# A Mamba layer's two-half scan: late half's convolution and dt moved ahead of the first scan, gates by tanh

### Which function is being tuned?

```python
mod = (_silu(L0_c) @ L0_wmod).reshape(1, 6, 1, -1)      # shift, 1+scale and gates of both sublayers
ga = (2 * (ga >= 0) - 1) * jnp.maximum(jnp.abs(ga), 0.25)
h = _layernorm(x) * (1 + ca) + sa
# mixer: E = 512 channels, N = 16 states, K = 4 taps, R = 128
proj = jnp.einsum('blh,eh->ble', h, in_proj_w)
h, gate = jnp.split(proj, 2, axis=-1)
h = jax.nn.silu(conv1d(h, conv_w) + conv_b)              # causal, by channel
dt, Bp, Cp = jnp.split(jnp.einsum('ble,pe->blp', h, x_proj_w), [R, R + N], axis=-1)
dt = jax.nn.softplus(jnp.einsum('blr,er->ble', dt, dt_proj_w) + dt_proj_b)
dA = jnp.exp(dt[..., None] * -jnp.exp(A_log))
dBu = (dt * h)[..., None] * Bp[:, :, None, :]
# scan over the tokens: s = s * dA_t + dBu_t
y = jnp.einsum('lben,bln->ble', states, Cp) + h * D
y = y * jax.nn.silu(gate)
x = x + ga * jnp.einsum('ble,he->blh', y, out_proj_w)
```

### Which lines change?

The late half's input projection, convolution, silu, dt projection and softplus come ahead of the first scan. Its B, C and u follow between the first tiles. The gates' silu(g) is written as 0.5 * g * (1 + tanh(g / 2)): tanh on ScalarE into the gate tile, the product from PSUM on VectorE, 0.5 in the product with y. No table is loaded between the tiles. Each chunk of the gate uses PSUM bank 7. The twelve modulation columns are made in the late half, one a tile from tile 110 on, and their weights are fetched after the early half's last exponential into a part of dt. GpSimd clamps the gates and multiplies the weights by them in steps 17 to 20 instead of 4 to 7. x is laid out by partition on the host, so that its loads are contiguous. exp(A_log) is made later in the prologue.

```diff
--- before.py
+++ after.py
@@ -46,20 +46,18 @@
 ON_DVE = 2, 0, 2
 LN_EPS, RMS_EPS = 1e-5, 1e-6
 CAP = 15.0
-BLOCK_A, BLOCK_B = 13, 37
-LATE_IN = 1, 2, 3, 4
-LATE_CONV = 3, 5, 7, 9
-EARLY_GATE = 8, 10, 12, 13
-GATES = 16
-LATE_X = 21
-LATE_DT = 27, 29, 31, 33
-LATE_BC, LATE_C = 36, 42
-COLUMNS = 45, 46, 47
-LATE_U = 50, 52, 54, 56
-LATE_GATE = 66, 69, 72, 75
-EARLY_Y = 82, 85, 88, 91
+LATE_BC = 8
+SKIP = 3, 6, 9, 12
+LATE_C = 14
+GATES = 17
+EARLY_GATE = 20, 24, 28, 32
+LATE_U = 40, 44, 48, 52
+LATE_GATE = 66, 70, 74, 78
+EARLY_Y = 83, 86, 89, 92
 EARLY_OUT = 95, 96, 103, 104
 X_TILES = 100, 108
+COLUMNS = 110
+U_BANKS = 4, 7, 6, 7
 
 ALU = mybir.AluOpType
 ACT = mybir.ActivationFunctionType
@@ -143,7 +141,7 @@
         u = sbt(mixer, "u", [P, 2, HT])
 
 
-        wcol2 = [a[:, HC:HC + 3, :].rearrange("p c e -> p (c e)") for a in (uT, gate)]
+        wcol2 = [dt_[:, 0:3, 0:HT], uT[:, 0:3, :]]
         wgate0 = [a[:, TC - 1, :] for a in (uT, gate)]
         c_sb = xn[0:NS, 0:HC, :].rearrange("p c d -> p (c d)")
         dtr = xn[:, HC:HC + 2, :].rearrange("p c d -> p (c d)")
@@ -257,7 +255,7 @@
             return ps[0:rows, b:b + n, :].rearrange("p b f -> p (b f)")
 
 
-        DT_BANKS = (4, 7, 6, 5)
+        DT_BANKS = (4, 7, 6, 5), (2, 3, 0, 2)
         OUT_BANKS = (7, 7, 0, 2)
         STEPS = NH * NS
         TILES = STEPS * EC
...
@@ -452,20 +449,17 @@
                 sp.dma_start(dst, d[name]).then_inc(s[signal], 16)
 
 
-            xv = d["x"].rearrange("(c p) f -> p c f", p=P)
-            sp.dma_start(x[:, 0:HC, :], xv[:, 0:HC, :]).then_inc(s["ld_x0"], 16)
+            sp.dma_start(x[:, 0:HC, :], d["x"][:, 0:HC, :]).then_inc(s["ld_x0"], 16)
             load(ident[:], "ident", "ld_ident")
             load(wcol0[:], "wcol0", "ld_mod0")
             load(small0[:], "small0", "ld_small")
             sp.dma_start(win[:, :, 0:E], d["win"][:, :, 0:E]).then_inc(s["ld_win"], 16)
-            sp.dma_start(x[:, HC:TC, :], xv[:, HC:TC, :]).then_inc(s["ld_x1"], 16)
+            sp.dma_start(x[:, HC:TC, :], d["x"][:, HC:TC, :]).then_inc(s["ld_x1"], 16)
             load(wx, "wx", "ld_mix")
             load(wdt, "wdt", "ld_mix")
             sp.dma_start(win[:, :, E:], d["win"][:, :, E:]).then_inc(s["ld_wing"], 16)
             for k in range(KC):
                 sp.dma_start(wgate0[k], d["wgate"][0][:, k, :]).then_inc(s["ld_mod"], 16)
-            for k in range(KC):
-                sp.dma_start(wcol2[k], d["wcol2"][:, k, :]).then_inc(s["ld_col"], 16)
             load(wo0[:], "wo0", "ld_ffn0")
             load(wf0[:], "wf0", "ld_ffn0")
             load(wlb[:], "wlb", "ld_ffn0")
@@ -493,7 +487,13 @@
                 spread_c(k)
             store_c(1)
 
-            for k in range(NS, NS + 8):
+            for k in range(NS, NS + 4):
+                spread_c(k)
+            sp.wait_ge(s["dA_ready"], NS * EC)
+            sp.wait_ge(s["sw_ready"], NS - 2)
+            for k in range(KC):
+                sp.dma_start(wcol2[k], d["wcol2"][:, k, :].rearrange("p (j e) -> p j e", j=3)).then_inc(s["ld_col"], 16)
+            for k in range(NS + 4, NS + 8):
                 spread_c(k)
             sp.wait_ge(s["in_mm"], NH * EC + TC)
             sp.wait_ge(s["dt_mm"], NH * EC)
@@ -535,13 +535,10 @@
                     mm(ps[:, b, :], zero16[:, 0:P], zero16[:, :], start=alone, stop=alone)
 
 
-            def mod_columns(b, w, n0, n, layer, first):
-                for i in range(n0, n0 + n):
-                    for f in range(KC):
-                        lo, col = i * D + f * P, i * KC + f
-                        for k in range(KC):
-                            last = mm(ps[:, b, col:col + 1], w[k][:, lo:lo + P], scs[:, layer, k:k + 1],
-                                      start=k == 0, stop=k == KC - 1)
+            def mod_column(b, w, n, layer, col):
+                for k in range(KC):
+                    last = mm(ps[:, b, col:col + 1], w[k][:, n * P:(n + 1) * P], scs[:, layer, k:k + 1],
+                              start=k == 0, stop=k == KC - 1)
                 return last
 
 
@@ -567,12 +564,16 @@
                 last.then_inc(s["ln_T"], 1)
 
             pe.wait_ge(s["constants_set"], 4)
-            keep_warm(20, 0)
+            keep_warm(14, 0)
             pe.wait_ge(s["c_silu"], 1)
             pe.wait_ge(s["ld_mod0"], 16)
-            mod_columns(7, [wcol0[:, k, :] for k in range(KC)], 0, 2, 0, 0).then_inc(s["mod_mm"], 1)
+            for n in range(2 * KC):
+                last = mod_column(7, [wcol0[:, k, :] for k in range(KC)], n, 0, n)
+            last.then_inc(s["mod_mm"], 1)
+            keep_warm(2, 0)
             pe.wait_ge(s["ld_ident"], 16)
             ln_transpose(0, 0, 0)
+            keep_warm(3, 4)
 
 
             def in_proj(th, j, b):
@@ -592,6 +593,7 @@
             pe.wait_ge(s["ln_h1"], 1)
...
@@ -617,8 +619,12 @@
                 last.then_inc(s["bc_mm"], 1)
 
 
-            def dt_proj(j, b):
-                mm(ps[:, b, :], wdt[:, j * P:(j + 1) * P], dtr, start=True, stop=True).then_inc(s["dt_mm"], 1)
+            def dt_proj(th, j):
+                if th == 0 and j == EC - 1:
+                    pe.wait_ge(s["bc_out"], 1)
+                if th and j == EC - 1:
+                    pe.wait_ge(s["dt_ready"], EC + 1)
+                mm(ps[:, DT_BANKS[th][j], :], wdt[:, j * P:(j + 1) * P], dtr, start=True, stop=True).then_inc(s["dt_mm"], 1)
 
 
             def u_transpose(src, b):
@@ -626,6 +632,11 @@
                     last = nc.tensor.transpose(ps[:, b, c * P:(c + 1) * P], src[:, c * P:(c + 1) * P], ident[:])
                 last.then_inc(s["u_T"], 1)
 
+
+            def late_in_proj(j):
+                if j == 0:
+                    pe.wait_ge(s["ln_h"], 1 + KC)
+                in_proj(1, j, j)
 
             pe.wait_ge(s["ld_mix"], 32)
             for j in range(EC):
@@ -638,32 +649,47 @@
                 if j >= 1:
                     last = bc_by_tokens(0, j, 5)
                 if j == 0:
-                    ln_transpose(0, 0, 1)
+                    late_in_proj(0)
+                    late_in_proj(1)
+                if j == 1:
+                    late_in_proj(2)
+                    late_in_proj(3)
             last.then_inc(s["bc_mm"], 1)
             pe.wait_ge(s["dtr_ready"], 1)
-            for j in range(EC - 1):
-                dt_proj(j, DT_BANKS[j])
-            c_transpose(0, 0)
-            dt_proj(EC - 1, DT_BANKS[EC - 1])
             for j in range(EC):
-                pe.wait_ge(s["u_ready"], j + 1)
-                if j == 1:
-                    pe.wait_ge(s["dt_ready"], EC)
-                u_transpose(u[:, j % 2, :], 4 + j)
+                dt_proj(0, j)
+
+
+            def early_u(j):
+                pe.wait_ge(s["u_ready"], j + 2)
+                if j == EC - 1:
+                    pe.wait_ge(s["uT_sb"], 2)
+                u_transpose(u[:, j % 2, :], U_BANKS[j])
+
+            pe.wait_ge(s["hc_ready"], NH * EC)
+            for j in range(EC):
+                last = low_rank(1, j, 0)
+            last.then_inc(s["x_mm"], 1)
+            early_u(0)
+            c_transpose(0, 1)
+            early_u(1)
+            pe.wait_ge(s["dtr_ready"], 2)
+            for j in range(EC):
+                dt_proj(1, j)
 
 
             def input_term(i):
                 k, j = i // EC, i % EC
                 th = k // NS
                 if j == 0:
-                    if k == 0:
-                        pe.wait_ge(s["db_ready"], 1)
-                    elif k == 1:
+                    if k == 1:
                         pe.wait_ge(s["skip_ready"], 2)
-                    else:
+                    elif k > 1:
                         pe.wait_ge(s["sw_ready"], k - 1)
-                if k % NS == 0:
-                    pe.wait_ge(s["uT_sb"], EC * th + j + 1)
+                if k == 0:
+                    pe.wait_ge(s["uT_sb"], j + 1)
+                    if j == 1:
+                        pe.wait_ge(s["dt_ready"], EC)
                 if i >= 3:
                     pe.wait_ge(s["scan_done"], i - 2)
                 for c in range(HC):
@@ -679,8 +705,9 @@
                 if th:
                     pe.wait_ge(s["y_evac"], c + 1)
                 else:
-                    pe.wait_ge(s["gate_silu"], c + 1)
+                    pe.wait_ge(s["dt_ready"], NH * EC)
                     pe.wait_ge(s["skip_ready"], 1)
+                    pe.wait_ge(s["bc_out"], 2)
                 clear(c)
                 tokens = slice((th * HC + c) * P, (th * HC + c + 1) * P)
                 for j in range(EC):
@@ -714,72 +741,53 @@
             added = 0
             for i in range(TILES):
                 input_term(i)
-                if i in LATE_IN:
-                    j = LATE_IN.index(i)
-                    if j == 0:
-                        pe.wait_ge(s["bc_out"], 2)
-                        pe.wait_ge(s["ln_h"], NH)
-                        pe.wait_ge(s["ln_h1"], NH)
-                    in_proj(1, j, j)
+                if i == 0:
```

(213 more changed lines are left out.)

5 lines of the change are left out of this document (2 added, 3 removed).

### What did one profiled run look like?

How to read it: one execution, slowest core, us unless ns; L and a number is a source line. 1 busy time by engine, 2 the same in 40 slices (tenths; PEclk the granted TensorE clock), 3 DMA queues, 4 the chain that set the end, 5 groups by cost and what they waited for, 6 DMA issues and landing times.

```text
span 395.5 us, 5854 instructions; the slowest of 8 cores (390.1 to 395.5 us)
## 1 busy us (share of the span) xinstructions
PE 343.5 (87%) x2223; PEld 270.9 (69%) x2223; DVE 268.7 (68%) x424; ACT 246.5 (62%) x403; POOL 192.2 (49%) x104
## 2 busy tenths in 40 slices
PE   6898987997979975999989999986998989969885
PEld 2565654875868965866988987865885744639674
DVE  2495799587755264887999899943349657861665
ACT  4368677998896555699699989960324462122420
POOL 1231065689999745596687789950000002050043
PEclk9699999999987586899999999999899998989999
DMA  6970200010111110011051121000997000000000
GB/s 151 223 284 3 107 29 27 28 53 0 56 46 36 27 31 27 27 55 53 28 158 42 41 53 55 0 2 12 327 307 333 2 0 0 1 2 0 2 2 14
DMA packets 11483, 26.11 MB, mean 66 GB/s; under 512 B 2592, under 2 KB 4256, under 8 KB 10688
## 3 DMA queue, kind: packets, MB, share of 16 engines
q1 hardware_dynamic: 11168, 25.72, 20.6%
q10 hardware_dynamic: 288, 0.03, 0.1%
HBM read 25.55 MB, written 0.20 MB: 65 GB/s over the span
## 4 chain that ended last, share of the span: by engine, by line
PE 33%; ACT 14%; DVE 8%; issue 3%; POOL 2%; POOLq 0%; DVEq 0%; ACTq 0%
ACT sw L1234 6%; ACT dA_ring L1223 5%; PE ps L709 4%; PE ps L674 4%; PE ps L694 3%; PE ps L865 3%; PE ps L1008 2%; PE ps L834 2%; PE ps L587 1%; POOL st_ring L1515 1%; PE ps L1037 1%; PE ps L565 1%; PE ps L825 1%; DVE x1n L1975 1%; PE ps L962 1%
## 5 line engine op out<-in xcount | busy, mean ns | idle before, releaser
L1508 POOL TENSOR_TENSOR st_ring<-st_ring,cbc 128x2048 f32<-128x2048 f32 x31 | 141.1, 4552 | 17.0 <-DVE st_ring L1712 15.2
L1234 ACT ACTIVATE sw<-uT,bct 128x512 f32<-128x512 f32 x120 | 85.4, 712 | 34.8 <-PE ps L674 34.1
L1712 DVE TENSOR_TENSOR_SCAN st_ring<-dA_ring,ps 128x512 f32<-128x512 f32 x64 | 76.2, 1213 | 41.8 <-PE ps L674 15.5
L1223 ACT ACTIVATE dA_ring<-dt_,aneg 128x512 f32<-128x512 f32 x128 | 90.2, 710 | 0.0
L674 PE MATMUL ps<-ident,sw 128*128 128x128 f32 x480 | 78.6, 290 | 8.7 <-DVE st_ring L1712 5.0
L1712 DVE TENSOR_TENSOR_SCAN st_ring<-dA_ring,carry,ps 128x512 f32<-128x512 f32 x64 | 77.2, 1265 | 7.1 <-PE ps L674 3.4
L694 PE MATMUL ps<-ident,st_ring 128*128 128x128 f32 x512 | 80.0, 286 | 1.4 <-POOL st_ring L1515 1.1
L694 PEld LDWEIGHTS ps<-ident,st_ring 128*128 128x128 f32 x512 | 64.8, 151 | 9.6 <-issue 6.9
L674 PEld LDWEIGHTS ps<-ident,sw 128*128 128x128 f32 x480 | 59.1, 149 | 17.4 <-DVE st_ring L1712 10.3
L1547 POOL TENSOR_TENSOR ks<-kk,wkt 128x512 f32<-128x512 f32 x2 | 2.6, 1320 | 57.9 <-ACT wkt L1384 57.9
L1562 POOL TENSOR_TENSOR g<-hT,g 128x512 f16<-128x512 f32 (+2 forms) x7 | 7.4, 1055 | 31.7 <-DVE g L2026 31.7
(11 more groups left out here) (333 smaller groups left out, 532.2 us busy)
## 6 DMA issues: line engine op xcount, KB each, us to landing
cbc<-c_rows SPq DMA_DIRECT2D x32, 256.0 KB, 3.1
w<-in_w_dram SPq DMA_DIRECT2D x3, 1600.0 KB, 23.1
x<-in_x_dram SPq DMA_DIRECT2D x2, 512.0 KB, 8.1
wmix<-in_win_dram SPq DMA_DIRECT2D x2, 512.0 KB, 10.2
wg<-in_wg_dram SPq DMA_DIRECT2D x1, 1024.0 KB, 8.2
wu<-in_wu_dram SPq DMA_DIRECT2D x1, 1024.0 KB, 11.2
wd<-in_wd_dram SPq DMA_DIRECT2D x1, 1024.0 KB, 14.2
uT<-in_wcol_dram SPq DMA_DIRECT2D x1, 768.0 KB, 10.7
```

Source lines behind the costliest of these rows:

```text
L1223: A(dA_ring[:, i % (2 * EC), :], dt_[:, j, half(th)], ACT.Exp, scale=aneg[:, n, j:j + 1])\
L1234: ins = A(sw[:, k % 2, c, :], uT[:, th * HC + c, :], ACT.Copy, scale=bct[:, th * HC + c, n:n + 1])
L1508: tt(states, states, over(cbc[:, k % RING, :].unsqueeze(1), [P, EC, HT]), ALU.mult).then_inc(s["cmul_done"], 1)
L1712: V.tensor_tensor_scan(st_ring[:, r, j, :], dA_ring[:, i % (2 * EC), :], ps[:, 4 + i % 3, :], first, ALU.mult, ALU.add).then_inc(s["scan_d ...
```

### How fast was the old version?

| | |
|---|---|
| median of 3 runs | 397.87 us (397.25 to 404.79) |
| the profiled execution | 397.41 us |
| its span on the slowest core | 395.5 us (all eight: 390.1 to 395.5) |
| mean granted TensorE clock of that core | 0.937 |
| busy: TensorE, VectorE, ScalarE, GpSimd | 343.5, 268.7, 246.5, 192.2 us |
| scans of the early half | 40.3 to 168.3 us |
| scans of the late half | 168.4 to 257.5 us |

### Faster or slower?

The kernel now needs 4.3% less time.

The changed kernel took 380.95 us (median of 4 runs, 379.56 to 381.07) against 397.88 us before. The ratio is 0.9572, with a 95% interval of 0.9542 to 0.9601: 4.3% or 17 us less time.

The account below looks back on a forecast made before the run. It took ScalarE, VectorE and TensorE work between early scans to stretch the early half. 38 us off there, less 10 before the first scan and 3 in the late half, gave 25 us less: 373 us, range 364 to 387.

Parts of the forecast that it names:

- The early half 38 us less.: Early half's 64 scans: with other engines' work cleared from between them, 1.4 us a tile, 90 us instead of 128.
- The first scan some 10 us later.: Before the first scan: 12 late taps 8.9 us, four late softplus 2.5 us, contiguous load of x gives back about 1 us.
- The late half 3 us more.: Late half's scans: four gate products on VectorE add 2.8 us; GpSimd's moved clamps and weight products fit its slack.
- The silu block after the last scan gives nothing.: Behind the last scan: the silu block had waited beside GpSimd, so removing it saves 0 us.
- No table changes inside the scans.: ScalarE during the scans: with gates by tanh no table changes there; before, silu and softplus blocks had four table loads.
- The way to the other side: Rival: clock stays half from before first scan, early tiles cost 1.8 us, GpSimd delays end 5 us; about 403 us.

### Why was the prediction right or wrong?

The forecast was 38 us off the early half, 10 us more before the first scan and 3 us more in the late half: 25 us less, 373 us. The time lay inside the range, 8 us over this: 17 us came off instead of 25. Part of that is luck. The early half gave 6 us more than forecast, and the start cost 12 us more, and the one hid half of the other.

**The main cause of the gain.** It is the way two small pieces of TensorE work are spread between the early scans, not the move of convolution and dt that the change is named after. With only these two on the kernel before (the modulation columns one a tile in the late half, and the late half's u transposed every third tile with its copy right behind the scan), the kernel reached a ratio of 0.9563; the whole change has 0.9572. (u is dt times h; TensorE transposes it and VectorE copies it out of PSUM.) The columns alone gave 0.9897. The other way round, putting only the u back as it was in the changed kernel cost 9 to 10 us (390.2 us instead of 381.0), and putting only the columns back as three blocks in the early half cost 4 to 5 us. Both of these leave convolution and dt ahead of the first scan. That move took much off the early half and gave it back at the start. The prediction listed the columns among other work between the scans and said nothing of the late u's copies. It had no term for the wait of TensorE on VectorE at all: three waits of 6.8 us together in the kernel before, 7.3 us in the changed kernel with the old u, none in the changed kernel.

**"The early half 38 us less."** It lost 44.2 us, and the scans run at 1.3 us a tile, a little better than the late half's 1.4 that the forecast took. The reason given, the work of ScalarE, VectorE and TensorE between the scans, was incomplete. Spreading columns and u brings 19.6 of the 44.2 (127.1 to 107.5 us with these two alone). The other 24.6 us are the rest of the change, above all the taps, the dt work, and the silu and softplus blocks with their table loads; how they divide among these was not run.

**"The first scan some 10 us later."** This is the step that failed: it is the mis-sized term. It came 21.7 us later (mean of 8 cores: 13.5 us up to the first low rank copy and 10.0 us from there to the first exponential, less 1.9 us since the first scan now starts 0.8 us behind that and not 2.6). ScalarE's timeline of the kernel after, from the last silu to the first exponential, shows where:

```profile
43.35 0.60 ACT L1202 ACTIVATE xn<-ps 128x512 f32<-128x512 f32 x1
...
46.11 0.69 ACT L1216 ACTIVATE dt_<-ps,small 128x512 f32<-128x512 f32 x1 [2.00 <-PE ps L627]
47.82 0.69 ACT L1216 ACTIVATE dt_<-ps,small 128x512 f32<-128x512 f32 x1 [1.02 <-PE ps L627]
...
53.51 0.60 ACT L1202 ACTIVATE xn<-ps 128x512 f32<-128x512 f32 x1 [2.75 <-PE ps L604]
55.69 0.69 ACT L1216 ACTIVATE dt_<-ps,small 128x512 f32<-128x512 f32 x1 [1.57 <-PE ps L627]
...
60.26 1.33 ACT L1235 ACTIVATE dA_ring<-dt_,aneg 128x512 f32<-128x512 f32 x2
```

From the first low rank copy to the first exponential it takes 16.9 us; before, the same stretch, with one half only, took 6.8 (30.79 to 37.62 us). The forecast counted four softplus there, 2.5 us. But the late half is a chain of its own: low rank product, copy, projection, softplus, and in this order of instructions it starts after the early projections. TensorE's timeline has the other part, and the window from 45 to 50 us its clock:

```profile
44.00 6.04 PE L627 MATMUL ps<-xn,wmix 128*128 128x512 f32 x8 [3.15 <-ACT xn L1202]
49.88 3.60 PE L604 MATMUL ps<-hc,wmix 128*128 128x512 f32 x8
...
54.62 3.60 PE L627 MATMUL ps<-xn,wmix 128*128 128x512 f32 x8
```

```profile
45.00:50.00 5.00, 5.00 (x9) 2.18 (x8) 1.38 (x2) 2.06 (x3) 0.75 (x1) 0.62 0.00 0
```

The early half's eight projection matmuls take 6.04 us behind the wait of 3.15 us, and the late half's eight of the same shape 3.60 us ten microseconds later; the granted clock is 0.62 from 45 to 50 us and 1.00 from 50 on. By the Trainium skill, page "TensorE: Matmul & The Clock Gate", part 1, the array runs at 1.2 GHz after it has been idle and at 2.4 GHz after it has been busy; the trace agrees, with 6.04 against 3.60 us.

Two runs split these 10 us. With TensorE's wait filled with matmuls of zeros, the stretch from the first low rank copy to the first exponential took 14.6 us instead of 16.9 on the four cores whose clock was 1.00 from 40 to 60 us: 2.3 us for the clock's fall. With the two chains overlapped it took 12.7 us on the four cores whose clock stayed at 1.00: another 1.9 us for the serial order. The other 5.8 us over the 6.8 of before are the late half's own steps, which no run here removed. With the chains overlapped the first scan came 4.0 us sooner and the kernel took 377.4 us.

The 13.5 us ahead of the chain are the twelve late taps with 9.1 us, as forecast, 2.3 us in which VectorE waits for GpSimd's additions between them, and early taps that begin 2.2 us later. The forecast had counted on x to arrive 1 us sooner through its contiguous load. It came later: VectorE starts on it at 7.7 us on average, against 5.9 before. The other four profiled executions with the new load have 7.1 to 7.6 us, and the two others with the old one 5.9 and 6.0. These kernels also differ in when c and the exponential of A_log are handled, so the layout isn't shown to be the cause.

**"The late half 3 us more."** It took 4.5 more. The four gate products are 0.69 us each, as forecast, but each also waits for ScalarE's tanh before it, 1.04 to 2.67 us:

```profile
155.02 0.69 DVE L1711 SCALAR_TENSOR_TENSOR gate<-gate,ps 128x512 f32<-128x512 f32 x1 [1.07 <-ACT gate L1253]
...
171.94 0.69 DVE L1711 SCALAR_TENSOR_TENSOR gate<-gate,ps 128x512 f32<-128x512 f32 x1 [2.67 <-ACT gate L1253]
```

Columns one a tile there cost about half a microsecond (89.6 against 89.1 us, with these alone moved).

**"The silu block after the last scan gives nothing."** Right: 138.8 us against 138.6 remain behind the last scan.

**"No table changes inside the scans."** Right: ScalarE loads a table at 58.97 us, for 1.28 us, and the next one only behind its last tile's work. The Trainium skill, page "ScalarE: Activation LUTs", section "Table sets: the hidden batching unit", says that exp and then tanh need one load, being in one set; the trace agrees. The same page of the Trainium skill, section "What ACT_TABLE_LOAD costs", gives 1283 ns for the load and about 2.66 us in all with a drain. The trace agrees on the load, 1.28 us, and shows no drain: the softplus before it ends at 58.95 us and the exponential starts at 60.26, so a change of table cost 1.3 us here.

**The way to the other side, "the clock falls before the first scan and stays at half".** Its first half happened: the clock is down to 0.62 from 45 to 50 us. Its second did not: it is back at 1.00 from 50 us, eleven before the first scan. GpSimd's moved work did not delay the end either: 0.2 us more lie behind the last scan.

### What carries over to other kernels?

- Moving work out of a loop into the prologue is only worth what the prologue doesn't pay back. Write down the chain that the moved work forms there, with every copy between two engines, not the sum of its instructions: here four softplus, put at 2.5 us, became 10 us.
- Where two engines hand over a single PSUM bank inside a pipelined loop, let the consumer's copy stand right behind the producing tile and the next use at least as many tiles later as the pipeline is deep. Three such handovers, two tiles apart and with the copy two tiles behind, cost 9 to 10 us here.
- Before crediting a large change with its gain, apply its small edits alone to the old kernel: two of them gave as much as all of it. Then take the same edits out of the new kernel, too.

### What did the runs show of the hardware?

- TensorE's granted clock can fall while the engine shows as busy. With three blocks of sixteen one-column matmul instructions between scans at full clock, it went from 1.00 (2.4 GHz) to 0.88 and 0.50 (1.2 GHz) in three windows of 5 us, all of them with 5.00 us of TensorE busy (its ends are modelled). In the kernel before, the stretch with these blocks, from 123 to 137 us, had a clock of 0.54.
- A granted clock of 0.81 can hold for over 100 us on single pairs of cores. With zeros on TensorE in a 3 us wait, core 5 had 0.81 in every window from 50 to 160 us, and four or six of the eight cores had a mean near 0.89 in all four executions. With the columns in three blocks and without the zeros, cores 0 and 1 show the same 0.81 from 50 to 100 us and from 140 to 160. So the zeros are not needed for it, and that they make it more frequent is not shown. The Trainium skill, page "TensorE: Matmul & The Clock Gate", part 1, tells of a limiter that holds a whole die at 13/16 of the clock once three of its cores run dense matmuls. The rows have 13/16, as 0.81, but on pairs of cores and not on whole dies: with the zeros, cores 2 and 3 were in it while 0 and 1, of the same die (cores 0 to 3), were at 1.00.
- The eight cores don't start level: x reaches VectorE between 6.5 and 9.6 us in the profiled execution of the changed kernel. A stretch inside the kernel agrees far better: the early half took 82.8 us on all eight cores. A small edit is therefore best read from such a stretch.
